# Degree one-hots at twice the rate in the first 25 turns, and the first product's rows scaled and stored in the later turns

## The chip, the cores and the metric

The kernel runs on one core of a Trainium2 chip. The metric is the device time of one execution in microseconds (us), from the runs of the kernel alone. A profiled execution gives a trace with the start and length of every instruction; its own time stands beside the time of the plain runs below, since the working is made on it.

The engines are named as the profile names them: PE is the matrix engine (PEld its weight loads), DVE the vector engine, ACT the scalar engine, POOL the engine that issues the indirect gathers, SP the engine that issues most of the other transfers. Each runs its own instructions in order and waits for semaphores that the others count up.

## The reference, cut to what matters

A graph network layer and a linear-attention layer share their input, and a mixture of experts follows. What the change touches is the graph part:

```python
deg = segment_sum(ones_like(row), row, num_segments=num_nodes)     # row: 100000 edges and 6250 self loops
deg_inv_sqrt = where(deg > 0, rsqrt(maximum(deg, 1e-30)), 0.0)
Lvals = -deg_inv_sqrt[row] * deg_inv_sqrt[col]
Lvals = where(row == col, Lvals + 1.0, Lvals)

def spmm(v):
    return segment_sum(Lvals[:, None] * v[col], row, num_segments=num_nodes)
out = matmul(x, weight[0]) + matmul(spmm(x), weight[1]) + ...      # to order 3: three products
```

The kernel regroups the three products (it applies the weights first, and so starts with `x @ weight[3]`). Each product needs its operand's rows scaled by `deg_inv_sqrt`. The attention part needs two sums over all rows, `KV = sum K v` and `sum K`, before its first query.

## The kernel before, in words

There are 6250 rows of 256 values, cut into 49 tiles of 128 rows (`NT` = 49). The program is a sequence of blocks, with a barrier of all engines between them: a sort of the edges, the first stage (`first_block`), three sparse products (`product_block`, k = 0, 1, 2), the gate, the experts and the end.

**The first stage** runs 49 turns, one a row tile, in loops of two turns (`turns`). In turn t:

- PE multiplies the normalised, transposed tile with three pairs of weight matrices: into the bank `KG` (keys and the order-0 term), `V3` (values and `x @ weight[3]`) and `W12`. Between them it turns the next tile over (`turn_x`) and builds six groups of dense adjacency blocks (`blocks`) from block one-hots. It then adds the tile's part to the attention sums (`kv`, half a bank) and calls `degrees(t)`.
- `degrees(t)` is 2 x 8 small matmuls that count the degrees of 16 columns of edges, from one-hots that DVE makes in `edge_hot(t)`. There are 800 such columns, so it takes 50 calls, the last one (`degrees(NT)`) after the last turn. The one-hots have two buffers.
- DVE evaluates the key function (`t_exp`, `t_k`), writes `t_out`, makes the block one-hots of the next turn (`block_hot`), then the edge one-hots of this one (`edge_hot`), then normalises tile t + 2 (`normalize`).
- ACT computes the exponential, and copies every PE result out of its bank: `keep_xt`, six `keep_blocks`, `t_v`, the tile of `rows_b` (`x @ weight[3]`), `t_term`.
- SP stores four tensors a turn: `xt`, `base`, `term`, `adjacency`.

After the last turn PE ends the accumulation, DVE copies the attention sums into `kv_bd` with 16 small copies, copies the degree counts, and works out `dinv` (the inverse root), `diag` and `back`, with a square root of ACT between.

**The first product** (k = 0) starts behind the barrier. ACT and DVE scale `rows_b` by `dinv` in seven groups of seven tiles (`stage`), and SP stores each group to `u_rows` in DRAM. ACT and DVE then split the first 21 tiles into three bfloat16 parts (`parts_`). When all seven stores have landed, POOL starts the indirect gathers from `u_rows`, ten a turn. PE starts when the parts and the folded attention matrix are there.

Of the kernel before, what the change touches and what calls it, by code (L numbers as in the profile page):

```python
# [7 lines left out]
BF16 = mybir.dt.bfloat16  # L8
# [740 lines left out]

def norm_stats(dve, s, stats, mean, var, rstd, ready, rooted):  # L750
# [14 lines left out]
def first_block(nc, outer, alloc, v):  # L765
# [14 lines left out]
    with ExitStack() as ctx:  # L780
        sb, sem_ = alloc(ctx, "first_")
        sem = lambda n: sem_("l1_" + n)
        hot_loc = sb("hot_loc", [P, 2, GB // 2, P, 2], BF16)
        hot_tile = sb("hot_tile", [P, 2, GB // 2, 2, NT, 2], BF16)
# [17 lines left out]
                                 "hot_made hot_used root_in root_done").split()}  # L802
# [9 lines left out]
        last = lambda t: isinstance(t, int) and t == NT - 1  # L812

        with nc.Block() as block:
            @block.sync
            def _(sp):
# [14 lines left out]
                def turn(t, h):  # L831
# [8 lines left out]
                turns(sp, turn)  # L840
                for h in range(2):
                    for n in ("stored", "out", "term", "adj_out"):
                        sp.wait_ge(S[f"{n}{h}"], 16 * len(range(h, NT, 2)))

            @block.scalar
            def _(act):
# [17 lines left out]

                keep_xt(0, 0)

                def turn(t, h):
# [13 lines left out]
                    act.copy(t_term[:, h, :], W12[:, :]).then_inc(S["termed"], 1)  # L881
                    keep_blocks(t, h, (4, 5))
                turns(act, turn)
                act.wait_ge(S["root_in"], 1)
                act.activation(root_[:, :], root_[:, :], ACT.Sqrt).then_inc(S["root_done"], 1)

            @block.vector
            def _(dve):
# [6 lines left out]
                norm_stats(dve, s, stats, mean[:, :], var[:, :], rstd[:, :], S["var_ready"], S["var_rooted"])  # L895
                dve.wait_ge(S["wts_in"], 16 * 6)
# [5 lines left out]

                def normalize(t, h):
                    wait_past(dve, S["xt"], t - 1)
                    dve.tensor_scalar(t_row[:, h, :], flat_a(t), col(mean, t), col(rstd, t), ALU.subtract, ALU.mult).then_inc(S["norm"], 1)
# [9 lines left out]
                def edge_hot(t):  # L915

                    for h in range(2):
                        c = t * (2 * GB) + h * GB
                        wait_past(dve, S["hot_used"], t * 2 + (h - 1))
                        paired = lambda x: x[e, ds(c, GB)].rearrange("p (i b) -> p i b", b=2).unsqueeze(2)  # L920
                        dve.tensor_tensor(hot_loc[e, h, :, :, :], paired(loc_e).to_broadcast([EP, GB // 2, P, 2]),
                                          lane[e, 0:P, :].unsqueeze(1).to_broadcast([EP, GB // 2, P, 2]), ALU.is_equal
                                          ).then_inc(S["hot_made"], 1)
                        for a, key in enumerate((tile_e, self_e)):
                            dve.tensor_tensor(hot_tile[e, h, :, a, :, :], paired(key).to_broadcast([EP, GB // 2, NT, 2]),
# [1323 lines left out]
```

## Time and profile before

| | us |
|---|---|
| median of 3 runs | 3553.05 |
| lowest and highest | 3552.24 to 3555.16 |
| the profiled execution's own time | 3558.19 |
| its span, first to last instruction | 3556.5 |
| PE busy over the span | 3108.5 (87%) |
| DVE busy | 1694.7 (48%) |
| ACT busy | 819.4 (23%) |
| POOL busy | 1797.5 (51%) |

The program is a chain of stages with a barrier between each two, so the shares above are averages over stages with different limits. The profile is read stage by stage: the slices of the span, then busy time in short stretches, then one turn in order of time, then what an engine waited for. In a row of the timeline the columns are start, length, engine, line and operation, the tensors, how many instructions the row merges, and in brackets the idle time ahead and what ended it.

### The profile page before, as it was taken

To read this page: it belongs to the slowest core of one execution; us is meant where nothing else is said; L and a number is where in the kernel's file an instruction comes from. 1 tells how busy PE (TensorE), PEld (TensorE's weight loads), DVE (VectorE), ACT (ScalarE), POOL (GpSimd) and SP (SyncE) were. 2 spreads that over 40 slices of the span, in tenths; PEclk is the share of its full clock that TensorE was granted. 3 is DMA by queue.
4 is the path that set the end of the run, shared out by engine and by line. 5 is a ranking of instruction groups with operands and counts; after the bars stand their busy time and mean duration, and the time that the engine had idled before them with its cause. 6 is when DMAs were issued, how large, how long until landed. Compare 5 with 4: busy or idle time off the path is not lost. (4 is left out here: it accounts for less than half of the span.)

```text
span 3556.5 us, 64639 instructions
## 1 busy us (share of the span) xinstructions
PE 3108.5 (87%) x22225; PEld 2674.2 (75%) x22225; DVE 1694.7 (48%) x3465; ACT 819.4 (23%) x2114; POOL 1797.5 (51%) x1760
## 2 busy tenths in 40 slices
PE   1834999949999999699999996999999994799985
PEld 1732555528999998588898885899999983699974
DVE  7887777764444444422222223344433336344546
ACT  4302555551000000200011002111111115233332
POOL 1001000007777777467777775566666653455550
PEclk9999999979999999899999998999999997999997
DMA  0022333345655565455555554455555542743336
GB/s 11 1 82 79 141 142 138 138 171 177 189 188 188 187 192 188 128 174 176 180 175 174 178 176 144 143 160 159 161 159 161 159 132 73 256 109 107 108 93 218
DMA packets 270234, 526.01 MB, mean 148 GB/s; under 512 B 45482, under 2 KB 172734, under 8 KB 270100
## 3 DMA queue, kind: packets, MB, share of 16 engines
q1 hardware_dynamic: 173220, 288.17, 23.8%
q0 software_dynamic: 81472, 222.21, 20.3%
q10 hardware_dynamic: 15408, 14.03, 1.9%
q8 instruction: 61, 1.00, 0.1%
q14 instruction: 73, 0.60, 0.1%
HBM read 407.87 MB, written 116.37 MB: 147 GB/s over the span
## 5 line engine op out<-in xcount | busy, mean ns | idle before, releaser
L1261 POOL DMA_INDIRECT prod_rows<-u_rows,cols x1470 | 1496.8, 1018 | 1144.8 <-issue 968.9
L1579 PE MATMUL bank<-prod_parts,prod_adj 128*128 128x256 bf16 x9261 | 1064.1, 273 | 4.4 <-DMA prod_adj<-adjacency 4.3
L1579 PEld LDWEIGHTS bank<-prod_parts,prod_adj 128*128 128x128 bf16 x9261 | 908.9, 98 | 118.9 <-DMA prod_adj<-adjacency 5.1
L1588 PE MATMUL bank<-prod_rows,prod_hot 128*128 128x256 f32 x2940 | 658.8, 379 | 0.0
L1588 PEld LDWEIGHTS bank<-prod_rows,prod_hot 128*128 128x128 f32 x2940 | 551.0, 190 | 71.4
L1482 DVE SCALAR_TENSOR_TENSOR rows_a<-bank,back,prod_term 128x256 f32 (+1 forms) x98 | 47.4, 484 | 543.6 <-PE bank L1588 543.6
L1482 DVE SCALAR_TENSOR_TENSOR rows_b<-bank,back,prod_term 128x256 f32 (+1 forms) x49 | 23.7, 484 | 523.2 <-PE bank L1588 523.2
L1381 DVE TENSOR_TENSOR prod_hot<-locs,iota 128x1280 f32<-128x1280 f32 (+1 forms) x147 | 218.8, 1488 | 10.4 <-issue 5.6
L2087 PEld LDWEIGHTS bank<-expert_col,expert_w_tile 128*128 128x128 f32 x1696 | 199.7, 194 | 7.6 <-issue 5.1
L2087 PE MATMUL bank<-expert_col,expert_w_tile 128*128 128x128 f32 x1696 | 200.9, 277 | 3.1 <-DVE expert_w_tile L2041 1.9
L2096 PE MATMUL bank<-expert_w,expert_hid_t 128*128 x848 | 200.8, 380 | 1.3 <-ACT expert_hid_t L2023 1.3
L1992 POOL DMA_INDIRECT moe_rows<-expert_res,dest x106 | 106.5, 1005 | 127.8 <-DVE expert_res L2058 124.5
L2023 ACT ACTIVATE expert_hid_t<-bank,expert_b 128x128 f32<-128x128 f32 x424 | 121.4, 369 | 212.9 <-PE bank L2087 207.1
L2096 PEld LDWEIGHTS bank<-expert_w,expert_hid_t 128*128 128x128 f32 x848 | 152.8, 190 | 17.9 <-issue 1.5
L1978 POOL DMA_INDIRECT expert_xin<-h_rows,token x110 | 126.0, 1145 | 68.1 <-issue 27.6
L1593 PE MATMUL bank<-prod_t_col,prod_w 128*128 128x128 f32 x784 | 122.5, 280 | 24.7 <-ACT prod_t_mt L1325 24.7
L863 ACT CAST first_made<-bank 128x512 bf16<-128x512 f32 (+1 forms) x294 | 143.6, 547 | 0.0
L2041 DVE COPY expert_w_tile<-expert_w 128x1024 f32 x108 | 80.0, 741 | 99.9 <-PE bank L2087 86.4
L1593 PEld LDWEIGHTS bank<-prod_t_col,prod_w 128*128 128x128 f32 x784 | 105.8, 196 | 25.9 <-issue 25.4
L1309 ACT ACTIVATE prod_u_row<-rows_b,dinv 128x256 f32 (+1 forms) x49 | 25.0, 510 | 429.8 <-DVE rows_b L1482 429.8
L1593 PE MATMUL bank<-prod_t_mt,prod_w 128*128 128x128 f32 x784 | 121.6, 278 | 0.0
L1001 PEld LDWEIGHTS bank<-first_hot_src,first_hot_dst 128*128 128x128 bf16 x1029 | 71.0, 97 | 57.0 <-issue 38.8
(399 smaller groups left out, 3897.3 us busy)
## 6 DMA issues: line engine op xcount, KB each, us to landing
prod_adj<-adjacency SPq DMA_DIRECT2D x147, 672.0 KB, 4.0
adjacency<-first_made SPq DMA_DIRECT2D x49, 672.0 KB, 3.0
prod_rows<-u_rows,cols POOLq DMA_INDIRECT x1470
expert_w<-in_L_ffn_w SPq DMA_DIRECT2D x32, 512.0 KB, 6.9
expert_b<-in_L_ffn_b ACTq DMA_DIRECT2D x106, 128.0 KB
term_rows<-first_t_term SPq DMA_DIRECT2D x49, 256.0 KB, 2.0
prod_t_col<-xt_rows SPq DMA_DIRECT2D x98, 128.0 KB, 2.7
prod_term<-term_rows SPq DMA_DIRECT2D x98, 128.0 KB
```

Source lines behind the costliest of these rows:

```text
L863: act.copy(made[:, h, FROM[g] * P:(FROM[g] + SIZES[g]) * P], BLOCKS[g % 3][:, 0:SIZES[g] * P]).then_inc(S["adj_kept"], 1)
L1261: pool.indirect_dma_start(rows[:, t % 2, i, :], None, u_d[k], bass.IndirectOffsetOnAxis(ap=cols[:, t * WIN + i:t * WIN + i + 1], axis=0)). ...
L1381: dve.tensor_tensor(hot[:, :, :], locs[:, ds(t * WIN, WIN)].unsqueeze(2).to_broadcast([P, WIN, P]), iota[:, 0:P].unsqueeze(1).to_broadcast ...
L1579: ins = pe.matmul(bank[6 + h][:, 0:C], adj[:, h, j * P:(j + 1) * P], parts_[:, j, m, :], start=j == 0 and m == 0, stop=False)
L1588: ins = pe.matmul(bank[6 + h][:, 0:C], hot[:, i, :], rows[:, h, i, :], start=False, stop=i == WIN - 1)
L1593: ins = pe.matmul(out_, lhs(c), rhs(c), start=c == 0, stop=c == n - 1)
L1978: pool.indirect_dma_start(xin[:, t % XS, :], None, v["h_d"], bass.IndirectOffsetOnAxis(ap=token[:, t:t + 1].bitcast(U32), axis=0)).then_in ...
L1992: pool.indirect_dma_start(v["moe_d"], bass.IndirectOffsetOnAxis(ap=dest[:, t:t + 1].bitcast(U32), axis=0), res[:, t % 4, :], None).then_in ...
L2023: act.activation(hid_t[:, t % 2, k, :], bank[2 + t % 2][:, k * P:(k + 1) * P], ACT.Relu, bias=b1[:, ds(x, 1), k:k + 1].rearrange("p a b -> ...
L2041: dve.tensor_copy(w1_tile[:, t % 2, :, :], w1[:, ds(x, 1), :, :].rearrange("p a k f -> p (a k) f")).then_inc(S["w1_kept"], 1)
L2087: ins = pe.matmul(bank[2 + t % 2][:, f * P:(f + 1) * P], w1_tile[:, t % 2, k, f * P:(f + 1) * P], col[:, t % 2, k, :], start=k == 0, stop= ...
L2096: ins = pe.matmul(bank[4 + t % 2][:, 0:C], hid_t[:, t % 2, k, :], w2[:, ds(x, 1), k, :].rearrange("p a f -> p (a f)"), start=k == 0, stop= ...
```

## The change

1. **Degrees in the first half.** `edge_hot` and `degrees` take an argument b, and run for b = 0 and 1 in each of the turns 0 to 24: 32 columns of edges a turn, with four one-hot buffers where there were two. PE runs `degrees(t - 1, b)` a turn later than DVE makes the one-hots, behind the block groups 0, 1 and behind the groups 2, 3, no longer behind `kv`.
2. **Turn 25** (`HALF`): PE closes the accumulation, DVE copies the counts and the half sum of the attention (`kv_half`), PE opens a new accumulation, and DVE and ACT work out `dinv`, `diag`, `back` there.
3. **Turns 26 to 48**: DVE scales two tiles of `rows_b` a turn (`scale_u`) and SP stores both with one more transfer a turn. The last three tiles follow behind the last turn.
4. The normalisation of tile t + 2 moves from DVE to ACT, as an `Identity` activation with scale and bias, ahead of `keep_blocks` 4 and 5.
5. The end of the stage adds `kv_half` in its 16 small operations, and has no degree work. The first product has no scaling, no stores, and POOL does not wait for them.

The diff, cut to its core:

```diff
+HALF = NT // 2 + 1
+def phases(eng, turn):
+    for t in range(2):
+        turn(t, t, True)
+    with eng.Fori(1, HALF // 2) as it:
+        turn(it * 2, 0, True)
+        turn(it * 2 + 1, 1, True)
+    turn(HALF - 1, 0, True)
+    turn(HALF, 1, False)
+    with eng.Fori(HALF // 2 + 1, NT // 2 - 1) as it:
+        turn(it * 2, 0, False)
+        turn(it * 2 + 1, 1, False)
+    for t in range(NT - 3, NT):
+        turn(t, t % 2, False)
...
# SP
+                def store_u(t, h):
+                    n = (t - FIRST_U) * 2
+                    sp.wait_ge(S["u_made"], n + 2)
+                    sp.dma_start(v["u_d"][0].rearrange("(t p) c -> p t c", p=P)[:, ds(n, 2), :], u_row[:, h, :, :]).then_inc(S[f"u_out{h}"], 16)
...
# ACT
+                def normalize(t, h):
+                    wait_past(act, S["xt"], t - 1)
+                    act.sem_inc(S["act_turn"], 1)
+                    act.activation(t_row[:, h, :], flat_a(t), ACT.Identity, scale=col(rstd, t), bias=col(shift, t)).then_inc(S["norm"], 1)
...
+                    if not isinstance(t, int) or t < NT - 2:
+                        normalize(t + 2, h)
                     keep_blocks(t, h, (4, 5))
-                turns(act, turn)
-                act.wait_ge(S["root_in"], 1)
-                act.activation(root_[:, :], root_[:, :], ACT.Sqrt).then_inc(S["root_done"], 1)
+                    if isinstance(t, int) and t == HALF:
+                        act.wait_ge(S["root_in"], 1)
+                        act.activation(root_[:, :], root_[:, :], ACT.Sqrt).then_inc(S["root_done"], 1)
+                phases(act, turn)
...
# DVE
-                def edge_hot(t):
+                def edge_hot(t, b):
                     for h in range(2):
-                        c = t * (2 * GB) + h * GB
-                        wait_past(dve, S["hot_used"], t * 2 + (h - 1))
+                        c = t * (4 * GB) + (2 * b + h) * GB
+                        wait_past(dve, S["hot_used"], t * 4 + (2 * b + h - 3))
...
+                def scale_u(n, h, b):
+                    dve.wait_ge(S["w3kept"], n + 1)
+                    dve.sem_inc(S["dsteps2"], 1)
+                    dve.tensor_scalar(u_row[:, h, b, :], flat_b(n), col(dinv, n), None, ALU.mult).then_inc(S["u_made"], 1)
...
-                    edge_hot(t)
-                    if not isinstance(t, int) or t < NT - 2:
-                        normalize(t + 2, h)
+                    if first:
+                        for b in range(2):
+                            edge_hot(t, b)
+                    elif isinstance(t, int) and t == HALF:
+                        finish_degrees()
+                    else:
+                        n = (t - FIRST_U) * 2
+                        wait_past(dve, S[f"u_out{h}"], (t - (FIRST_U + h)) * 8)
+                        for b in range(2):
+                            scale_u(n + b, h, b)
+                phases(dve, turn)
+                for i, t in enumerate(LEFT):
+                    h = (i // 2 + 1) % 2
+                    dve.wait_ge(S[f"u_out{h}"], 16 * len(range(FIRST_U + h, NT, 2)))
+                    scale_u(t, h, i % 2)
...
# PE
                     blocks(t, h, (0, 1))
+                    if counting and past(t, 1):
+                        degrees(t - 1, 0)
...
                     blocks(t, h, (2, 3))
+                    if counting and past(t, 1):
+                        degrees(t - 1, 1)
+                        if not first:
+                            pe.matmul(sums, zeros[:, :], wkg[:, 0, 0:CK * (P + 1) + 2 * NT], start=False, stop=True).then_inc(S["counted"], 1)
...
                     blocks(t, h, (4, 5))
+                    if isinstance(t, int) and t == HALF:
+                        pe.wait_ge(S["degs_kept"], 1)
+                        pe.matmul(kv, zeros[:, :], wkg[:, 0, 0:CK * (P + 1)], start=True, stop=False)
...
-                    degrees(t)
-                turns(pe, turn)
-                degrees(NT)
```

How the order moves. **PE, inside the loop of the first stage**, from a turn's third product to the next turn's first. `first_w` is the weight pair of `W12`, `first_wkg` that of `KG`, `first_hot_src` the block one-hots, `first_hot_tile` the edge one-hots. Before:

```order
L990 MATMUL bank<-first_w,first_t_col 128x512 x2
L694 REGISTER_ALU
L1001 MATMUL bank<-first_hot_src,first_hot_dst 128x128 x4
L694 REGISTER_ALU
L1001 MATMUL bank<-first_hot_src,first_hot_dst 128x128 x3
L1035 MATMUL bank<-first_t_v,first_t_k 128x129 x2
L1009 MATMUL bank<-first_hot_tile,first_hot_loc 128x98 x8
L1007 REGISTER_ALU
L1009 MATMUL bank<-first_hot_tile,first_hot_loc 128x98 x8
L990 MATMUL bank<-first_wkg,first_t_col 128x512 x2
```

Now, in the loop of the later turns:

```order
L1054 MATMUL bank<-first_w,first_t_col 128x512 x2
L694 REGISTER_ALU
L1065 MATMUL bank<-first_hot_src,first_hot_dst 128x128 x4
L694 REGISTER_ALU
L1065 MATMUL bank<-first_hot_src,first_hot_dst 128x128 x3
L1111 MATMUL bank<-first_t_v,first_t_k 128x129 x2
L1054 MATMUL bank<-first_wkg,first_t_col 128x512 x2
```

The 16 edge matmuls between the attention sum (`first_t_v,first_t_k`) and the next `KG` product are gone from this place. In the loop of the first turns they stand behind the block groups instead:

```order
L1065 MATMUL bank<-first_hot_src,first_hot_dst 128x128 x3
L1072 ISA
L1074 MATMUL bank<-first_hot_tile,first_hot_loc 128x98 x8
L1072 REGISTER_ALU
L1074 MATMUL bank<-first_hot_tile,first_hot_loc 128x98 x8
L1054 MATMUL bank<-first_wv,first_t_col 128x512 x2
...
L1074 MATMUL bank<-first_hot_tile,first_hot_loc 128x98 x8
L1072 REGISTER_ALU
L1074 MATMUL bank<-first_hot_tile,first_hot_loc 128x98 x8
L1054 MATMUL bank<-first_w,first_t_col 128x512 x2
```

Each of the two batches is 16 matmuls and stands between block matmuls and a wide product.

**ACT, from the square root in turn 25 into the loop of the later turns.** Before, the square root stood behind the last turn, and the stage scaling followed:

```order
L885 ACTIVATE root<-root 128x49
L814 UNCONDITIONAL_BRANCH
L1265 UNCONDITIONAL_BRANCH
L1273 ACTIVATE prod_rows<-rows_b,dinv 128x256 x28
L1283 ACTIVATE prod_parts<-rows_b,dinv 128x256 x2
L1281 CAST prod_parts<-prod_hot 128x256
```

Now:

```order
L900 CAST first_made<-bank 128x512
L900 CAST first_made<-bank 128x384
L932 ACT_TABLE_LOAD
L932 ACTIVATE root<-root 128x49
L763 UNCONDITIONAL_BRANCH
L763 ISA
L914 ACT_TABLE_LOAD
L914 ACTIVATE first_t_exp<-first_t_exp 128x256
L888 REGISTER_ALU
L694 REGISTER_ALU
L891 COPY first_t_col<-bank 128x256
```

The load of the exponential's table stands inside the loop, behind its branch row, so it runs once in each pass of two turns; the 28 scaling activations are gone from the product.

## Rows read from the trace of the kernel before

**Rows 1.** the page: busy tenths of PE in 40 equal slices of the span.

```profile
PE   1834999949999999699999996999999994799985
```

**Rows 2.** stretches: length; busy PE, PEld, DVE, ACT, POOL; clock, DMA share, GB/s.

```profile
650.00:700.00 50.00, 47.35 (x320) 28.36 (x319) 36.26 (x77) 25.62 (x62) 0.00 (x0) 1.00 0.35 140
...
750.00:800.00 50.00, 1.69 (x4) 0.29 (x2) 27.25 (x91) 27.25 (x71) 8.32 (x8) 0.50 0.57 189
...
850.00:900.00 50.00, 50.00 (x366) 44.96 (x364) 21.83 (x33) 4.12 (x10) 38.41 (x39) 1.00 0.60 190
```

**Rows 3.** the timeline of one turn of the first stage, 339.46 to 348.04 us.

```profile
339.46 1.94 PE L990 MATMUL bank<-first_wkg,first_t_col 128*128 128x512 f32 x4
...
342.47 0.97 ACT L863 CAST first_made<-bank 128x512 bf16<-128x512 f32 x2
...
343.63 0.56 PE L1001 MATMUL bank<-first_hot_src,first_hot_dst 128*128 128x128 bf16 x7
...
345.22 0.68 DVE L921 TENSOR_TENSOR first_hot_loc<-loc_e,lane 125x1024 bf16<-125x1024 bf16 x1
...
346.70 0.54 PE L1009 MATMUL bank<-first_hot_tile,first_hot_loc 125*128 125x98 bf16 x8
...
347.24 0.35 DVE L925 TENSOR_TENSOR first_hot_tile<-self_e,lane 125x392 bf16<-125x392 bf16 x1
347.52 0.41 DVE L905 TENSOR_SCALAR first_t_row<-rows_a,mean,rstd 128x256 f32 x1
...
347.65 0.55 PE L1009 MATMUL bank<-first_hot_tile,first_hot_loc 125*128 125x98 bf16 x8 [0.42 <-DVE first_hot_tile L925]
...
348.04 1.94 PE L990 MATMUL bank<-first_wkg,first_t_col 128*128 128x512 f32 x4
...
350.02 0.42 DVE L936 TENSOR_SCALAR first_t_exp<-bank 128x256 f32<-128x256 f32 x1 [2.10 <-PE bank L990]
...
350.48 0.42 ACT L869 ACTIVATE first_t_exp<-first_t_exp 128x256 f32<-128x256 f32 x1 [2.92 <-DVE first_t_exp L936]
```

**Rows 4.** what PE waited for in the first stage: us in total, times, longest.

```profile
PE bank L1009 <- DVE first_hot_tile L925: 21.5, 50, 1.0
```

**Rows 5.** the timeline behind the last turn, to the first product.

```profile
745.80 0.66 PE L1035 MATMUL bank<-first_t_v,first_t_k 128*128 128x129 f32 x4
...
747.18 0.33 SPq L839 DMA_DIRECT2D adjacency<-first_made  x1
...
749.70 1.31 PE L1041 MATMUL bank<-first_wkg,first_zeros 128*128 128x356 f32 x2
751.12 0.18 DVE L960 COPY kv_bd<-bank 32x32 f32<-32x32 f32 x1 [1.87 <-PE bank L1041]
...
754.40 0.26 DVE L962 COPY degs<-bank 128x98 f32<-128x98 f32 x1
...
756.70 0.41 DVE L973 TENSOR_SCALAR back<-dinv 128x49 f32<-128x49 f32 x2
758.26 2.90 ACT L1273 ACTIVATE prod_rows<-rows_b,dinv 128x256 f32<-128x256 f32 x7 [3.04 <-PEq L121]
...
782.53 0.89 ACT L1283 ACTIVATE prod_parts<-rows_b,dinv 128x256 bf16<-128x256 f32 x2
...
803.10 2.07 PE L1593 MATMUL bank<-prod_t_col,prod_wq 128*128 128x128 f32 x8 [0.84 <-DVEq L1466]
```

**Rows 6.** DMA issues of the first stage: KB each, median us to landing.

```profile
adjacency<-first_made SPq DMA_DIRECT2D x49, 672.0 KB, 3.0
term_rows<-first_t_term SPq DMA_DIRECT2D x49, 256.0 KB, 2.0
```

**Rows 7.** the timeline of ACT at the second product's start.

```profile
1468.04 1.28 ACT L1277 ACT_TABLE_LOAD   x1 [4.63 <-PEq L121]
1469.97 0.24 ACT L1277 ACTIVATE var<-var 128x49 f32<-128x49 f32 x1 [0.65 <-DVEq L760]
```

**Rows 8.** the timeline of DVE there, at its first tile from DRAM.

```profile
1478.31 0.43 DVE L1403 TENSOR_SCALAR prod_t_row<-prod_m_in,mean,rstd 128x256 f32<-128x256 f32 x1 [7.59 <-DMA prod_m_in<-m_rows]
```

More of the change, by code:

```diff
@@ L801, in first_block @@
                                  "block_hot adj_made adj_kept adj_out0 adj_out1 "
-                                 "hot_made hot_used root_in root_done").split()}
+                                 "hot_made hot_used root_in root_done counted degs_kept u_made u_out0 u_out1 dsteps2").split()}
+        shift = v["shift1"]
+        FIRST_U = HALF + 1
+        LEFT = range(2 * (NT - FIRST_U), NT)
         e = slice(0, EP)
@@ L839, in turn @@
                     sp.dma_start(adj_d[:, ds(t * (KD * P), KD * P)], made[:, h, :]).then_inc(S[f"adj_out{h}"], 16)
-                turns(sp, turn)
+                    if not isinstance(t, int) and not first or isinstance(t, int) and t >= FIRST_U:
+                        store_u(t, h)
+                phases(sp, turn)
+                for i, t in enumerate(LEFT):
+                    sp.wait_ge(S["u_made"], t + 1)
+                    sp.dma_start(rowtile(v["u_d"][0], t), u_row[:, (i // 2 + 1) % 2, i % 2, :]).then_inc(S[f"u_out{(i // 2 + 1) % 2}"], 16)
                 for h in range(2):
@@ L843, in _ @@
                         sp.wait_ge(S[f"{n}{h}"], 16 * len(range(h, NT, 2)))
+                    sp.wait_ge(S[f"u_out{h}"], 16 * (len(range(FIRST_U + h, NT, 2)) + len([i for i in range(len(LEFT)) if (i // 2 + 1) % 2 == h])))
             @block.scalar
@@ L1066, in product_block @@
         extra_cols, extra_locs, extra_tiles = sb("extra_cols", [P, G], U32), sb("extra_locs", [P, G], BF16), sb("extra_tiles", [1, G], I32)
-        BY_DVE = range(1, NG, 2)
         RING = WIN * P // C
         rest = hot[:, :, :].rearrange("p g r -> p (g r)").rearrange("p (t c) -> p t c", c=C)
-        stage = [rows[:, 0, 0:GU, :], rows[:, 1, 0:GU, :]]
         if k < 2:
@@ L1266, in _ @@
             def _(act):
-                if k == 0:
-                    for g in range(0, NG, 2):
-                        if g >= 2:
-                            act.wait_ge(S[f"first_out{g % 2}"], 16 * (g // 2))
-                        for i in range(GU):
-                            t = g * GU + i
-                            act.activation(stage[g % 2][:, i, :], cur[:, t, :], ACT.Copy, scale=dinv[:, t:t + 1]).then_inc(S["u_by_act"], 1)
-                else:
+                if k:
                     var_ = var if k == 1 else h2_var
```

100 lines of the change are left out of this document (45 added, 55 removed).

## The prediction

> **What bounds the kernel now.** I read the slices of the page first [rows 1]: PE is at nine tenths or more nearly everywhere from the fifth slice on. The ninth slice reads 4; it is where the first stage ends and the first product begins, and the change is about that hole and the stage ahead of it, slices five to eight. Then the stretches [rows 2]: in the first stage PE is busy 47.35 of 50 us at full clock (1.00), with DVE at 36.26 and ACT at 25.62; in the hole PE is busy 1.69 of 50, and its clock stands at 0.50; in the product PE is busy all of the 50 us while DMA has a share of 0.60 at 190 GB/s.
>
> Then one turn [rows 3]. It takes 348.04 - 339.46 = 8.58 us. All that is not edge matmul takes 346.70 - 339.46 = 7.24. The remaining 1.34 is two batches of 8 edge matmuls with a gap of 0.42 between them, in which PE waits for the last edge one-hots of DVE. The waits say that it is so in every turn: 50 times, 21.5 us in all [rows 4]. DVE for its part idles 2.10 us until PE's next `KG` product is there. So a turn is bound by a ring: PE's `KG`, DVE's list up to the second set of one-hots, PE's second batch. Neither engine is full.
>
> Last the hole [rows 5]. From the last attention sum (745.80) to the end of DVE's small operations (756.70 + 0.41 = 757.11) are 11.3 us; the stage scaling and its stores run from 758.26 to 782.53, when ACT is free for the parts; PE's first product matmul starts at 803.10.
>
> **The change, part by part.** The sum is made on the profiled execution (3558.19 us, of which the span is 3556.5) and then taken off the median 3553.05; the profiled run lies 0.14% above it.
>
> *Edge work leaves the ring.* PE now does degrees(t - 1) in turn t, from one-hots made a turn earlier, so the 0.42 has no cause. Behind 48 turns 1.34 us goes: -64.3. Put back are 25 x 4 = 100 batches of 8. One costs between 0.39 (from the second batch's start at 347.65 to the next product at 348.04) and 0.54 (the length of a row, its tail included); bf16 matmuls between other bf16 matmuls are nearest to the first, I take 0.40: +40.0 (39 to 54). A turn of the first 25 comes to 7.24 + 4 x 0.40 = 8.84, one of the later turns to 7.24. Together **-24.3** (-25 to -10).
>
> *What covers it.* DVE gets two more sets of one-hots. Two sets take 347.52 - 345.22 = 2.30 [rows 3], the normalisation it gives up 0.41, the turn grows by 0.26, so its idle time falls from 2.10 to 2.10 - 2.30 + 0.41 + 0.26 = 0.47 us. That is little, but it is left; if it goes, DVE sets the turn. The four buffers don't bind: a set waits for the batch four sets back, which PE finishes early in the same turn. In the later turns two scalings (0.41 each) replace two sets, and DVE idles 2.8 us even at 7.24.
>
> ACT gets the normalisation. It idles 2.92 us ahead of each exponential [rows 3]. An activation with a scale takes between 2.90 / 7 = 0.41 and 0.89 / 2 = 0.45 [rows 5]; no row has scale and bias from SBUF on this size, so up to 0.6 is open, I take 0.45. In the later turns that leaves 2.92 - 1.34 - 0.45 = 1.13 us. The order of instructions shows one thing that the diff does not: a table load stands inside the second loop, once in each pass of two turns, ten in all. A load is 1.28 us [rows 7], 0.15 more than the idle time. The exponential comes 0.15 late in even turns. Behind it stand the group copies: group 0 is out by 342.47 + 0.97 / 2 = 342.96, and PE's group 3, which needs its bank, is the last three of the seven matmuls from 343.63, so about 343.86 [rows 3]: 0.9 us of room. I put the load at **0** (0 to +4).
>
> *DMA.* Nothing is added but the moved 49 tiles: one more store of 256 KB a turn in the later turns, behind `adjacency` in SP's list; behind it waits the next turn's `xt` store, whose buffer ACT needs back only two turns later. A turn's stores are 672 + 256 + 128 + 128 = 1184 KB [rows 6], with this 1440 KB in 7.24 us, 204 GB/s. The product moves 190 at a share of 0.60 with PE fully busy [rows 2]. Cost nothing; up to 0.2 us a turn if stores came back late.
>
> *Turn 25.* PE gets two clearing products, of 356 and 258 columns. The only row of the first is 1.31 us, in the stretch where the clock falls from 1.00 to 0.50 [rows 2, 5]; scaled by columns from the 512-column product at full clock (1.94 for four matmuls, here two each [rows 3]) both are 1.94 / 2 x (356 + 258) / 512 = 1.2 us (at most 2.3). DVE waits for `counted`, with the next turn's t_exp queued behind it; PE waits for `degs_kept`, but two products later, so that is hidden. ACT takes the root only behind its last group copy and a 1.28 load, and loads again for the next exponential. DVE's small operations behind it are 757.11 - 754.40 = 2.7 us long now [rows 5], root included. I get t_exp of turn 26 about 2.3 us late, the exponential 1.3 later still, and the copy of group 0 that PE's group 3 waits for 1.5 us late. **+2.7** (+1.2 to +6).
>
> *The end of the stage.* Now 11.3 us. Gone are two degree batches, the rest of the edge one-hots and the 2.7 us. New is a wait: DVE scales the last tile only when the last pair store has landed, and the 16 additions to `kv_bd` (751.12 to 754.40, 3.3 us) are queued behind. That store is issued behind `adjacency`, 1.4 + 0.35 us after the last attention sum starts; such stores land 2.0 to 3.0 us after issue [rows 6], and it has 672 KB ahead of it. So landing at 3.7 to 5.4, one scaling 0.41, then 3.3: 7.4 to 9.1 us in place of 11.3. **-2.8** (-3.9 to -2.2).
>
> *The product's start.* The parts start at once: 782.53 - 758.26 = **-24.3**. The 803.10 - 782.53 = 20.6 us from there to PE's first matmul stay. POOL begins its gathers at once, which is off the path: PE uses them only at the end of its turn 0. Behind the barrier POOL's list holds only gathers, SP's only the loads that PE and DVE need.
>
> *The stage's start.* One more small DVE operation: **+0.2**.
>
> Sum: -24.3 + 2.7 - 2.8 - 24.3 + 0.2 = **-48.5 us**. On the profiled run 3558.2 becomes 3509.7, on the median 3553.05 becomes **3504.5**.
>
> **Rivals.**
>
> *ACT binds the later turns.* For it: 1.13 us of room, and a load of 1.28. A load followed by a wait of its own, or a slow normalisation, makes the exponential late by more than 0.9, and PE's group 3 waits for the copy. If the exponential is 1.5 late in even turns, PE loses 0.45 to 0.6 in each of ten: +5; if 0.75 us in all 23 turns, +17: 3509 to 3522. Against it: at the second product's start a load ends at 1469.32, and the next activation starts 0.65 later, held by DVE [rows 7]. The Trainium skill (ScalarE: Activation LUTs, What ACT_TABLE_LOAD costs) puts a switch of tables at 1.28 us plus a drain of 1.38. The first part is this trace's, for the second these 0.65 us have no room; by the page the loop would give the +5.
>
> *DVE binds the first 25 turns.* Its 0.47 us rests on sets that start 1.15 apart. If the four buffers' waits break the overlap and a set costs its three lengths in full, 0.68 + 0.35 + 0.35 = 1.38 [rows 3], DVE's turn is 8.84 - 0.47 + 4 x 0.23 = 9.29, and 24 turns lose 0.45: 3515.
>
> *The product's start is held by transfers.* Gathers, two adjacency tiles and the weights now start together. At the second product's start, where they do, DVE waited 7.59 us for one tile [rows 8]. Here the first need is 20.6 us away, so it is covered by a factor of two. If not, up to 8 us: 3512.
>
> *The edge work was not what the ring cost.* If another wait takes the place of the 0.42 and the later turns stay near 8.58, what is left is the hole: -24.3 - 2.8 + 2.7 + 0.2 + 25 x 0.26 = -17.7: 3535. Against it: no other wait of PE has a place in the stage.
>
> *Slower.* The same DVE list in the first 25 turns, far worse: to lose the 48.5 a turn must pass 8.84 + 48.5 / 25 = 10.8 us, so a set must cost more than 1.75 where it costs 1.15. At 2.0 it is +25: 3578. Only a new interlock between `hot_used` and `hot_made` would do that; PE's batch needs sets one turn old, so I see none.
>
> **Chances.** Forecast 0.68, ACT 0.12, DVE 0.08, transfers 0.05, no gain in the turns 0.04, slower 0.03. The low ends of all open terms together give 3500, the high ends 3526; the range 3497 to 3522 takes 0.1% more below and leaves out the last of the high ends, since all would have to meet, and holds the first four cases. A measurement of this kernel can tell about 0.2% (7 us) from no change; all cases but the last are faster by more: faster 0.96, within 0.01, slower 0.03.
>
> **What would show it.** The profile of the changed kernel should have: turns of 8.8 to 9.0 and 7.2 to 7.4 us; no wait of PE for edge one-hots; DVE idling about 0.5 us ahead of t_exp in the first turns; a PE wait of one to two microseconds for a group copy in turn 26 and hardly any later; 7 to 9 us from the last attention sum to DVE's last operation; the parts about 1 us behind that, and PE's first product matmul 20 to 21 us behind the parts' start, with POOL long at work. A first turn above 9.2, a later turn above 7.6, or a wait of the parts or of PE for a transfer there would break it.

## The result, and the profile after

The changed kernel takes 3498.46 us in the median of three runs (3498.32 to 3500.19), against 3553.05 before: a ratio of 0.9847, 95% interval 0.9824 to 0.9869. That is 54.6 us less, where 48.5 less (3504.5 us) was predicted. Run again beside later experiments it took 3499.78 (ratio 0.9853, interval 0.9838 to 0.9868). The profiled execution took 3498.32 us, and its span is 3496.4.

First the page's busy tenths of PE, then busy time in four stretches (length; busy PE, PEld, DVE, ACT, POOL; clock, DMA share, GB/s): first turns, later turns, the hole, the first product.

```profile
PE   1843999969999999699999995999999994899985
```

```profile
400.00:450.00 50.00, 50.00 (x413) 32.13 (x412) 48.07 (x104) 29.21 (x71) 0.00 (x0) 1.00 0.38 146
620.00:670.00 50.00, 50.00 (x273) 28.20 (x272) 29.68 (x57) 39.83 (x88) 0.00 (x0) 1.00 0.54 205
700.00:750.00 50.00, 23.24 (x117) 14.15 (x116) 29.29 (x85) 26.69 (x69) 18.10 (x17) 0.69 0.53 180
800.00:850.00 50.00, 50.00 (x381) 45.12 (x380) 24.62 (x36) 4.68 (x11) 38.72 (x38) 1.00 0.59 184
```

Against [rows 2], PE is now busy for all of the 50 us in the first stage, where it was busy for 47.35. DVE has gone from 36.26 to 48.07 in the first turns and is nearly full; in the later turns it has 29.68, and ACT has risen to 39.83. The product runs as it did: PE full, DMA at 0.59 with 184 GB/s.

What PE waited for in the first stage (us in total, times, longest), and then the timeline of PE in one first and one later turn:

```profile
PE bank L1065 <- ACT first_made L900: 1.8, 1, 1.8
PE bank L1054 <- ACT first_t_col L891: 0.5, 1, 0.5
```

```profile
478.06 1.88 PE L1054 MATMUL bank<-first_wkg,first_t_col 128*128 128x512 f32 x4
...
480.40 0.91 PE L1074 MATMUL bank<-first_hot_tile,first_hot_loc 125*128 125x98 bf16 x16
...
486.26 0.66 PE L1111 MATMUL bank<-first_t_v,first_t_k 128*128 128x129 f32 x4
486.76 1.45 PE L1054 MATMUL bank<-first_wkg,first_t_col 128*128 128x512 f32 x3
...
622.42 1.88 PE L1054 MATMUL bank<-first_wkg,first_t_col 128*128 128x512 f32 x4
...
629.60 1.88 PE L1054 MATMUL bank<-first_wkg,first_t_col 128*128 128x512 f32 x4
```

The 50 waits for edge one-hots of [rows 4] are gone. A first turn takes 486.76 - 478.06 = 8.70 us, a later one 629.60 - 622.42 = 7.18, and from turn 1 on all turns of a kind agree to 0.01. The predicted lengths were 8.84 and 7.24. A batch of eight edge matmuls costs (8.70 - 7.18) / 4 = 0.38 us, where 0.40 was taken.

The timeline in turns 25 and 26, where the degrees are finished:

```profile
544.98 0.83 PE L1100 MATMUL bank<-first_wkg,first_zeros 128*128 128x356 f32 x2
...
549.62 1.28 ACT L932 ACT_TABLE_LOAD   x1
550.91 0.25 ACT L932 ACTIVATE root<-root 128x49 f32<-128x49 f32 x1
551.18 1.28 ACT L914 ACT_TABLE_LOAD   x1
...
552.63 0.41 DVE L997 TENSOR_SCALAR back<-dinv 128x49 f32<-128x49 f32 x2
553.27 0.42 DVE L1004 TENSOR_SCALAR first_t_exp<-bank 128x256 f32<-128x256 f32 x1 [0.22 <-DVE back L997]
...
554.94 0.35 PE L1065 MATMUL bank<-first_hot_src,first_hot_dst 128*128 128x128 bf16 x3 [1.75 <-ACT first_made L900]
```

These two turns take 9.73 and 9.11, together 2.96 us more than 8.70 + 7.18. The one stall, 1.75 us, is PE's group 3 waiting for ACT's copy of group 0, as predicted, behind the late `t_exp`. ACT's second table load is over at 552.46, before `t_exp` starts, so it adds nothing of its own.

The end of the stage and the product's start, in the timeline; they answer to [rows 5]:

```profile
715.04 0.66 PE L1111 MATMUL bank<-first_t_v,first_t_k 128*128 128x129 f32 x4
...
716.80 0.45 SPq L860 DMA_DIRECT2D u_rows<-first_u_row  x1
...
720.41 0.35 DVE L979 TENSOR_SCALAR first_u_row<-rows_b,dinv 128x256 f32<-128x256 f32 x1 [4.30 <-DMA u_rows<-first_u_row]
720.68 0.17 DVE L1036 TENSOR_TENSOR kv_bd<-bank,first_kv_half 32x32 f32<-32x32 f32 x1
...
723.76 0.17 DVE L1037 TENSOR_TENSOR kv_bd<-bank,first_kv_half 32x1 f32<-32x1 f32 x1
725.10 0.91 ACT L1338 ACTIVATE prod_parts<-rows_b,dinv 128x256 bf16<-128x256 f32 x2 [8.70 <-PEq L121]
...
745.63 2.07 PE L1641 MATMUL bank<-prod_t_col,prod_wq 128*128 128x128 f32 x8 [0.84 <-DVEq L1514]
```

From the last attention sum to DVE's last addition are 8.89 us (11.31 before). DVE's last scaling starts 3.6 us after the issue of the store that it waits for. ACT's parts start 1.17 behind the additions, and PE's first matmul of the product 20.53 behind that (20.57 before). The 24.3 us of scaling and storing are gone in full.

Up to this matmul the account, in profiled executions, is this:

| | predicted | measured |
|---|---|---|
| start of the first `KG` product | +0.2 | +0.98 |
| the 48 steps from `KG` to `KG`, turns 25 and 26 included | -21.6 | -31.7 |
| last attention sum to the end of DVE's work | -2.8 | -2.4 |
| the product's start | -24.3 | -24.3 |
| sum | -48.5 | -57.5 |

That is 803.10 - 745.63 = 57.5 us ahead, more than the 54.6 of the plain runs. Something behind this point takes time back, and nothing in the prediction speaks of it. The last but one group of experiments below gives the cause. (The spans of the two profiled executions can't show it: they differ by 60.1 us, since from the gate's first matmul to the end the execution before took 616.1 us, and all twelve other traces of this case, the kernel before with idle instructions added among them, took 606 to 611 there.)

### The profile page after: what moved, and what is told of

Its sections match the earlier page's. It is cut to its first block and busy times, and to the rows that moved or that the text cites. A ratio compares the mean times of both kernels' runs of the same rounds, so it can differ in the third digit from the quotient of the medians.

```text
span 3496.4 us, 64840 instructions
## 1 busy us (share of the span) xinstructions
PE 3090.0 (88%) x22229; PEld 2670.1 (76%) x22229; DVE 1685.0 (48%) x3446; ACT 843.3 (24%) x2144; POOL 1803.1 (52%) x1760
## 3 DMA queue, kind: packets, MB, share of 16 engines
q1 hardware_dynamic: 173524, 288.17, 24.3%
```

## The experiments

**Was it the ring, and what did it cost?** Two kernels answer from both sides: the kernel before with the edge matmuls' place alone changed, and the changed kernel with that place undone.

```diff
 # e1_ring_cut, against the kernel before (four one-hot buffers besides)
                     blocks(t, h, (0, 1))
+                    if past(t, 1):
+                        degrees(t - 1, 1 - h, (0,))
...
                     blocks(t, h, (2, 3))
+                    if past(t, 1):
+                        degrees(t - 1, 1 - h, (1,))
...
-                    degrees(t)
```

> The kernel before with one part of the change alone: four one-hot buffers, and PE runs degrees(t - 1) in turn t, its first batch behind block groups 0, 1 and its second behind groups 2, 3. The rate stays at two batches a turn, and the scaling, the normalisation and the product's start stay where they were. The theory (the ring PE, DVE, PE set the turn, and each pass through PE's loop cost 0.24 us because PE stood idle in that ring): every turn is 7.18 + 2 x 0.38 = 7.94 us, no longer in two lengths, so 48 x (8.70 - 7.94) = 36.6 us less than before, 3514 to 3518 us. First rival (the loop's crossing is a cost of its own and stays): 24 x 0.24 = 5.8 us more, turns alternating between 7.94 and 8.18, 3520 to 3524. Second rival (the gain of the change in the stage comes from emptying the later turns of edge work, not from the place of that work): the turns stay at 8.6 to 8.8, 3548 to 3553.

Measured: 3515.84 us (3514.68 to 3519.73), ratio 0.9897, interval 0.9881 to 0.9914. The turns are 7.95 and 7.97 us, and PE waits for no one-hot. So the place of these matmuls alone gives 36 us, two thirds of the whole. The two more buffers that it needs give nothing by themselves: in the turns of the kernel before, DVE has no wait for a free one-hot buffer. The turn agrees with 7.18 + 2 x 0.38 = 7.94, and the first rival's 0.24 us at each pass of the loop is not there.

```diff
 # e2_in_ring, against the changed kernel
-                    if counting and past(t, 1):
-                        degrees(t - 1, 0)
...
-                        degrees(t - 1, 1)
...
                     ins.then_inc(S["sum"], 1)
+                    if first:
+                        degrees(t, 0)
+                        degrees(t, 1)
                 phases(pe, turn)
```

> The changed kernel with its edge matmuls put back where they stood before, behind the attention sums of the same turn, at the doubled rate (four batches a turn in the first 25 turns); all else as in the changed kernel. The ring theory: the turn is KG to t_exp's start 1.98, DVE's work to the edge sets 3.8, four sets 4.6, the last batch 0.4, so about 10.7 us against the 8.70 of the changed kernel, 25 x 2.0 = 51 us more, 3547 to 3551 us, and PE waits for DVE's one-hots in each of the 25 turns. Rival (doubling the rate with early stores is the gain, the place doesn't matter): 3498 to 3502.

Measured: 3572.18 us (3569.66 to 3576.26), ratio 1.0053, interval 1.0036 to 1.007. It is slower than the kernel before, and 72 to 74 us slower than the changed one in its two sets of runs, not 51. The sign and the mechanism are the ring's, but the price was short by some 22 us. The timeline of PE and DVE in two turns, and busy time in two stretches, show what came on top:

```profile
404.35 1.94 PE L1054 MATMUL bank<-first_wkg,first_t_col 128*128 128x512 f32 x4
...
412.55 0.55 PE L1074 MATMUL bank<-first_hot_tile,first_hot_loc 125*128 125x98 bf16 x8 [0.41 <-DVE first_hot_tile L971]
...
413.70 0.55 PE L1074 MATMUL bank<-first_hot_tile,first_hot_loc 125*128 125x98 bf16 x8 [0.59 <-DVE first_hot_tile L971]
...
414.85 0.55 PE L1074 MATMUL bank<-first_hot_tile,first_hot_loc 125*128 125x98 bf16 x8 [0.60 <-DVE first_hot_tile L971]
...
415.45 3.65 PE L1054 MATMUL bank<-first_wkg,first_t_col 128*128 128x512 f32 x4
...
419.13 0.42 DVE L1004 TENSOR_SCALAR first_t_exp<-bank 128x256 f32<-128x256 f32 x1 [4.35 <-PE bank L1054]
```

```profile
400.00:450.00 50.00, 42.62 (x311) 25.39 (x308) 36.32 (x81) 21.97 (x52) 0.00 (x0) 0.93 0.27 102
415.50:418.90 3.40, 3.40 (x4) 1.26 (x5) 0.00 (x0) 0.00 (x0) 0.00 (x0) 0.50 0.01 5
```

PE waits three times at the end of each turn. The turn without more is 404.35 to 415.45, 11.1 us (10.7 expected). But in the next one the same four `KG` matmuls take 3.65 us in place of 1.94. The granted clock of just these microseconds is 0.50, the lower of TensorE's two levels (1.2 GHz for 2.4); over 50 us it is 0.93. `KG` heads the ring, so the whole turn waits on it: nine of the turns 1 to 24 are 12.4 to 12.8 us long, the others 10.9 to 11.1 (turn 0 is long too, and turn 25 has the slow `KG`). The kernel before waits once a turn in the same place, and its clock in that stage reads 1.00 [rows 2].

```diff
 # e7_pe_loop4, against the kernel before
-                turns(pe, turn)
+                turn(0, 0)
+                turn(1, 1)
+                turn(2, 0)
+                turn(3, 1)
+                with pe.Fori(1, NT // 4) as it:
+                    for i in range(4):
+                        turn(it * 4 + i, i % 2)
+                turn(NT - 1, 0)
```

> The kernel before with PE's loop over four turns a pass in place of two; the other engines keep their loops of two. If the 0.24 us by which every second turn of the kernel before is longer is PE's own crossing of its loop, three of four turns are 8.58 and one is 8.82, and the 49 turns take 12 x 0.24 = 2.9 us less. If it is DVE's crossing (DVE is in the ring too), turns go on alternating 8.58 and 8.82, and nothing changes.

Measured: one run, 3547.49 us beside 3552.13 (3550.16 to 3556.66). The trace decides better than one time. The `KG` products, one row of each turn:

```profile
401.17 1.94 PE L990 MATMUL bank<-first_wkg,first_t_col 128*128 128x512 f32 x4
...
409.75 1.94 PE L990 MATMUL bank<-first_wkg,first_t_col 128*128 128x512 f32 x4
...
418.34 1.94 PE L990 MATMUL bank<-first_wkg,first_t_col 128*128 128x512 f32 x4
...
427.14 1.96 PE L990 MATMUL bank<-first_wkg,first_t_col 128*128 128x512 f32 x4
```

The next one in the timeline of the kernel before, behind the 339.46 and 348.04 of [rows 3]:

```profile
356.86 1.95 PE L990 MATMUL bank<-first_wkg,first_t_col 128*128 128x512 f32 x4
```

Three turns of four are now 8.58 to 8.60 us and every fourth is 8.80 to 8.82. Before, every second one was 8.78 to 8.82. So the extra 0.2 is PE's own passage through its loop's end. In these kernels it costs only where PE waits in the ring: the changed kernel's turns of a kind and those of e1 are one length to 0.02 us, though PE passes the same loop ends.

**How near is DVE to setting the first turns?**

```diff
 # e6_norm_dve, against the changed kernel: normalize(t + 2, h) back on DVE
-                    act.activation(t_row[:, h, :], flat_a(t), ACT.Identity, scale=col(rstd, t), bias=col(shift, t)).then_inc(S["norm"], 1)
+                    dve.tensor_scalar(t_row[:, h, :], flat_a(t), col(mean, t), col(rstd, t), ALU.subtract, ALU.mult).then_inc(S["norm"], 1)
```

> The changed kernel with the normalisation of tile t + 2 put back on DVE, at the end of its list. In the changed kernel DVE idles 0.24 us ahead of t_exp in the first turns. If DVE is that near to setting the turn, 0.35 to 0.41 us of work more makes each of the first 25 turns 0.1 to 0.2 us longer (8.8 to 8.9), 2.5 to 4 us in all, and the later turns stay at 7.18: 3501 to 3503 us. Rival (0.24 is no margin of DVE's but time that the handshake needs anyway): each of the 25 turns grows by the whole 0.35 to 0.41, 9 to 10 us, 3507 to 3509. Third case (DVE's sets can slide against PE by a turn): no change, 3498.

Measured: 3503.68 us (3500.57 to 3507.23). First turns alternate between 8.70 and 9.10, 0.20 more in the mean. The timeline of PE and DVE there:

```profile
404.77 0.44 PE L1047 MATMUL bank<-ident,first_t_row 128*128 128x128 f32 x2 [0.18 <-DVE first_t_row L945]
...
413.74 0.42 DVE L1000 TENSOR_SCALAR first_t_exp<-bank 128x256 f32<-128x256 f32 x1 [0.32 <-PE bank L1052]
```

DVE idles once in two turns and PE waits once: both are at their limit. The turns fit the first case (0.1 to 0.2 each), but turn 1 lost another 1.9 us waiting for its normalised tile, and turns 25 and 26 lost 1.2: 7.4 us up to the product's first matmul. The whole is only 3.9 to 5.2 us above the changed kernel, since e6 does not have the loss of some 5 us that is traced below. So the normalisation on ACT is a needed part of the change.

**Does ACT bind the later turns?** Turns 26 and 27 are written out, which takes the table load out of the loop; then a kernel with two loads in every second turn.

```diff
 # e3_load_out, against the changed kernel
     turn(HALF, 1, False)
-    with eng.Fori(HALF // 2 + 1, NT // 2 - 1) as it:
+    turn(HALF + 1, 0, False)
+    turn(HALF + 2, 1, False)
+    with eng.Fori(HALF // 2 + 2, NT // 2 - 1) as it:
 # e8_two_loads, besides
                     keep_blocks(t, h, (4, 5))
+                    if not isinstance(t, int) and not first and h == 0:
+                        act.activation(var[:, 0:1], var[:, 0:1], ACT.Sqrt)
```

> The changed kernel with turns 26 and 27 written out ahead of the second loop, so that ScalarE's table for the exponential is loaded once behind the root and no longer at the head of each pass. If the load hides in ScalarE's idle time, as the changed kernel's trace shows (the exponential starts 0.01 us behind the load, and no wait of PE follows), the later turns stay at 7.18 us and the time at 3498 to 3499. If a load also costs a drain of its own that reaches PE, ten of them go and the time falls by up to 5 us, to 3493.

> The kernel with turns 26 and 27 written out, and in it one small square root on ScalarE (one column of a buffer that nothing reads any more) at the end of every even turn of the second loop, nine passes. It brings two table loads in a row, 2 x 1.28 us, and about 0.2 us of its own, 2.8 in all, where the changed kernel has one load of 1.28. It measures ScalarE's room in a turn. ScalarE idles 1.04 us ahead of the exponential, and the copy that PE's group 3 waits for is out 0.89 us ahead of it. By that working the exponential comes 1.75 late and PE stalls 0.85 in one turn of two: 9 x 0.85 = 7.7 us more, 3504 to 3508. Rival one (ScalarE's idle time of the whole turn, 1.04 + 0.38 + 0.75 = 2.17, is the room): 0.6 us more in one turn of two, 5 to 6 us. Rival two (PE has more room than that, since the other engines slide): nothing, 3498. Rival three (each switch has a drain of 1.4 as well): 2.8 more each, 30 us and more, 3528.

Measured: e3 3492.90 us (3491.10 to 3494.12), e8 3504.51 (3504.02 to 3505.46). The e3 time is that of its rival, the drain. Its trace says otherwise: the later turns are 7.18 us as before, and the product's first matmul starts at 746.70, not earlier than in the changed kernel (745.63; turn 0 was 1.5 us longer in that execution). All of the gain lies behind it. In e8 the turns with two loads are 8.23 us, 1.05 more, nine times. ACT and PE there:

```profile
650.37 1.28 ACT L933 ACT_TABLE_LOAD   x1
651.66 0.20 ACT L933 ACTIVATE var<-var 128x1 f32<-128x1 f32 x1
651.87 1.28 ACT L916 ACT_TABLE_LOAD   x1
653.17 0.42 ACT L916 ACTIVATE first_t_exp<-first_t_exp 128x256 f32<-128x256 f32 x1
...
654.38 0.35 PE L1069 MATMUL bank<-first_hot_src,first_hot_dst 128*128 128x128 bf16 x3 [0.87 <-ACT first_made L902]
```

The stall at PE's group 3 is 0.87 us where 0.85 was worked out from a room of 0.89; the other 0.18 of the longer turn no row names. So ACT has about 0.9 us of room in a later turn past its 1.04 of idle time, and one load is well inside both. Each activation starts 0.01 to 0.02 us behind the load. The Trainium skill (ScalarE: Activation LUTs, What ACT_TABLE_LOAD costs) has 1.28 us for a load, which the trace shows, and 1.38 of drain on top for every switch, which it does not. As a number the time fell into the expected 3504 to 3508, but from two errors that cancel: its base was e3's 3492.9, and it lost 11.6 us and not 7.7. Nine times 1.05 are 9.4 of these; the other 2 are of the size by which single executions differ (from the gate on, e8's trace took 2.6 us more than e3's).

**Where did e3 gain 5.6 us?** Counted from the product's first matmul to the first one of the gate's block, the changed kernel needs 2142.7 us, the kernel before 2137.3 and e3 2137.5. Compared step by step, most of the difference arises at the starts of products two and three, where PE waits for ACT's first `prod_t_mt`. These are the rows of that group (last columns: idle ahead, and what ended it) of the kernel before, the changed one and e3, one after the other:

```profile
L1325 ACT ACTIVATE prod_t_mt<-bank,prod_b1c,prod_g1c 128x128 f32<-128x128 f32 x98 | 39.0, 447 | 6.1 <-issue 6.1
```

```profile
L1380 ACT ACTIVATE prod_t_mt<-bank,prod_b1c,prod_g1c 128x128 f32<-128x128 f32 x98 | 39.0, 447 | 10.3 <-issue 10.3
```

```profile
L1382 ACT ACTIVATE prod_t_mt<-bank,prod_b1c,prod_g1c 128x128 f32<-128x128 f32 x98 | 38.9, 446 | 6.1 <-issue 6.1
```

"issue" is time in which nothing that the profile shows was waited for. ACT has the same instructions there in all three; what differs is how many stand ahead of them in its code: by my count 111 more than before in the changed kernel, 34 more than that in e3. Two kernels move the code and nothing else:

```diff
 # e9_after_padded: n = 34 in the changed kernel; e10_before_padded: n = 111 in the kernel before
+                for _ in range(n):
+                    act.sem_inc(S["pad"], 1)
                 act.wait_ge(S["var_ready"], 1)
```

> The changed kernel once more, unchanged, beside the next two. 3497 to 3500 us, with ScalarE idle 5.3 and 4.9 us ahead of its first prod_t_mt operation in the second and third product, for nothing that the profile names.

> The changed kernel with 34 instructions more on ScalarE that only count up a semaphore nobody waits for, where it waits 25 us at the first stage's start. Nothing else differs, but everything behind in ScalarE's code stands 34 places later, as in e3_load_out. That run came out 5.6 us below the changed kernel, with no gain up to the product's first matmul; what differed was that ScalarE idled 3.0 and 3.1 us in place of 5.3 and 4.9 ahead of its first prod_t_mt operation in products two and three, with PE waiting on it. If the place of the code makes this, the padded kernel idles 3.0 there too and takes 3492.5 to 3494.5 us. If it came from the loop that e3_load_out rearranged, or from chance between executions, nothing changes: 3497 to 3500.

> The kernel before with 111 such counting instructions at the same spot, so that ScalarE's code of the products stands where it stands in the changed kernel. If the place alone makes it, ScalarE now idles about 5 us ahead of its first prod_t_mt operation in products two and three, where the kernel before idled 3.0 and 3.1, and the time is 4 to 6 us above the kernel before, 3556 to 3559. If not, no change (the 111 instructions lie in 25 us of waiting): 3551 to 3554.

Measured: the changed kernel again 3499.78 us (3498.78 to 3500.77), with 34 idle instructions more 3494.67 (3493.64 to 3496.35); the kernel before 3553.01 (3549.55 to 3558.26, 15 runs), with 111 more 3559.20, ratio 1.0019, interval 1.001 to 1.0028. In timelines of ACT at the second product of the changed kernel, of e9 and of e10:

```profile
1441.32 0.81 ACT L1380 ACTIVATE prod_t_mt<-bank,prod_b1c,prod_g1c 128x128 f32<-128x128 f32 x2 [5.32 <-issue]
```

```profile
1440.82 0.81 ACT L1382 ACTIVATE prod_t_mt<-bank,prod_b1c,prod_g1c 128x128 f32<-128x128 f32 x2 [3.06 <-issue]
```

```profile
1500.03 0.81 ACT L1327 ACTIVATE prod_t_mt<-bank,prod_b1c,prod_g1c 128x128 f32<-128x128 f32 x2 [5.39 <-issue]
```

More instructions made one kernel 5.1 us faster and the other 6.2 slower, with the idle time going along: 3.0 to 3.1 us against 4.9 to 5.7, twice in each execution. Over both products the idle time is 4.7 us less of the 5.1 and 4.4 more of the 6.2; the rest is not placed. (e6 has other counts of ACT instructions too, idles 3.0 and 2.9 there, and so shows only a part of its 7.4 us.) This is shown: the change costs some 5 us by where it leaves ACT's later code, and e3's gain was that. What inside the chip makes the 2 us of each product is not shown. The Trainium skill (Runtime: NRT & Kernel Launch, Instruction fetch mechanics) says that code is brought in by blocks and that a taken branch out of the blocks at hand waits for a fetch. ACT does pass over skipped branches just ahead of this operation, and the trace has a row for each of the two: from the first to the next instruction are 0.43 us in the kernel before, in e3 and in e9, and 2.26 to 2.53 in the changed kernel, run again too, and in e10; the second takes 2.2 to 2.8 in all of them. (In e6 the first is the slow one, and the second takes 0.16.) So the 2 us are one more slow branch, and the rows are consistent with the page, though none of them shows a fetch.

**The end of the stage, and the best version.**

```diff
 # e4_own_buffer, against the changed kernel
                 for i, t in enumerate(LEFT):
-                    h = (i // 2 + 1) % 2
-                    dve.wait_ge(S[f"u_out{h}"], 16 * len(range(FIRST_U + h, NT, 2)))
-                    scale_u(t, h, i % 2)
+                    dve.wait_ge(S["w3kept"], t + 1)
+                    dve.sem_inc(S["dsteps2"], 1)
+                    dve.tensor_scalar(u_left[:, i, :], flat_b(t), col(dinv, t), None, ALU.mult).then_inc(S["u_made"], 1)
 # e5_all: e3 and e4 together; SP, ahead of the last term and adjacency stores; DVE, behind the block one-hots
+                    if last(t):
+                        store_u(t, h)
+                        left()
...
+                        if isinstance(t, int) and t == FIRST_U:
+                            finish_roots()
```

> The changed kernel with a buffer of its own for the last three tiles of u_row, so that VectorE scales them without waiting for the pair store. If that wait sets the stage's end, VectorE's 16 additions start behind kv_end, at about 1.1 us from the last attention sum's start, and end 4.4 us from it in place of 8.89; what then ends the stage is the landing of the last store, some 3 us behind its issue at 3.3, about 6.5. Gain 2.0 to 2.5 us: 3496. Rival (the block's end is bound by the stores in either case, so the wait of VectorE cost nothing): no change, 3498.5.

> An attempt at a version that beats both: the changed kernel with turns 26 and 27 written out, the own buffer for the last three tiles, their stores and the last pair store issued ahead of the last term and adjacency stores, and VectorE's work on the roots moved from turn 25 to turn 26 behind the block one-hots. Expected: 3 to 4 us off the end of the stage (VectorE's additions end 4.4 us from the last attention sum, the last store lands at about 4.5), and the stall of PE in turn 26 shorter by 1.2 (the exponential waits for ScalarE's two loads and no longer for VectorE's list): 4 to 5.5 us less than the changed kernel, 3493 to 3495. Rival (the stores move the wait elsewhere, the loads are what holds turn 26): 3496 to 3498.

Measured: e4 3495.19 us (3494.79 to 3498.07), e5 3488.85 (3488.29 to 3493.06), ratio 0.982, interval 0.9807 to 0.9834. In e4, the timeline of PE, SP and DVE at the stage's end, and of PE at the product's start:

```profile
715.30 0.66 PE L1112 MATMUL bank<-first_t_v,first_t_k 128*128 128x129 f32 x4
...
717.55 2.40 SPq L877 DMA_DIRECT2D u_rows<-first_u_left  x3
...
719.60 0.17 DVE L1038 TENSOR_TENSOR kv_bd<-bank,first_kv_half 32x1 f32<-32x1 f32 x1
722.94 0.39 SPq L1215 DMA_DIRECT2D prod_wq<-in_L_mix_Wq  x1
```

```profile
743.48 2.08 PE L1642 MATMUL bank<-prod_t_col,prod_wq 128*128 128x128 f32 x8 [0.84 <-DVEq L1515]
```

The additions end 4.5 us from the last attention sum, and the next block starts 3.2 behind them, where it was 1.2: now the last stores hold the end. From the last attention sum to the product's first matmul 2.4 us are gained, as expected (the medians differ by 3.3 to 4.6). In e5 the stores go ahead, the product's first matmul comes 26.2 us behind the last attention sum (30.6 in the changed kernel, 28.2 in e4), and turn 26 is 7.85 us long, 1.26 less. With turn 0's variation that is 5.6 us up to this matmul. The 5 us of ACT's code place, which e5 shares with e3 (it idles 3.0 and 2.9 us), come on top: together nearly the 9.6 to 10.9 us by which e5 is below the two sets of runs of the changed kernel. It came out below the expected 3493 to 3495 because of these 5 us, which the expectation did not have. It beats both kernels.

## Why the prediction was right, and where it missed

- **The ring.** Shown from both sides: e1 has 36 us of the gain with no other part of the change, e2 loses 72 to 74 with only that undone (at the doubled rate, so with three waits a turn, and with the clock's share in it). The rival that the turns would not shrink is dead.
- **The step that missed** is the term "edge work leaves the ring", -24.3 with bounds -25 to -10. With turns 25 and 26 taken out it measured about -34.7, beyond its better bound. Both turn lengths came out below the stated 8.8 to 9.0 and 7.2 to 7.4. Of the 10 us missed, 5.1 are the 47 turns of before that averaged 8.69 and not the 8.58 of the one turn in [rows 3]; e7 shows that the difference is PE's passage through its loop, which costs only while PE waits in the ring. I had read one short turn and set it against new turns of the same kind. Another 2.8 are 7.18 for 7.24 (47 times), where the `KG` product is 1.88 us long and no longer the 1.94 that it was behind PE's wait; 2.0 are 0.38 for 0.40 (100 batches), and 0.4 is turn 0.
- **Turns 25 and 26**: +2.96 for +2.7, with the stall where it was put. In part this is luck, since the steps to it don't fit: `t_exp` was to come 2.3 us late and the exponential 1.3 later still, which with 0.9 of room would be a stall of 2.7, not the 1.5 in the sum. In the trace `t_exp` is some 2.7 late, and the exponential starts 0.45 behind it (553.72), as in every first turn: the load was already done.
- **DVE's cover**: 0.24 us of idle time was left, not 0.47. Of the difference 0.14 is the shorter turn (8.70 for 8.84), and 0.09 that the normalisation had held DVE for only 0.32 us from its start to the next operation's (e6), not for its whole length of 0.41. e6 shows how little that is: with the normalisation back, both engines are at the limit. The rival that DVE binds did not come, but it was 0.24 us away and not 0.47.
- **ACT and the table load**: cost 0, as put, though the normalisation takes 0.50 and not 0.45 and the exponential of an even turn starts 0.27 late and not 0.15. The room of 0.9 us was worked out right, and e8 measured the stall past it to 0.02 us. The rival with a drain is refuted by the rows of e8.
- **The end of the stage**: -2.4 for -2.8, with the wait for the store as named (it ended at 5.4, the late end of the 3.7 to 5.4 put); e4 takes it away for 2.4 more.
- **The product's start**: -24.3 exactly, and neither gathers nor weights held it. That rival is dead.
- **The stage's start**: +0.98 for +0.2. Some 0.6 of this stands ahead of anything that the change touches: the stage's first load is issued at 291.04 and not at 290.42, and at 290.57 in the changed kernel run again, so it differs by execution.
- **Not in the prediction at all**: about 5 us lost at the starts of products two and three by the place of ACT's code. No rival came near it. Without it the kernel would have been at 3494, below the range's low end of 3497. So it is partly luck that the whole agrees: a missed gain of 10 and a missed loss of 5 have opposite signs. The sum of what was measured, -57.5 + 5.4 = -52.1, leaves 1 to 2.5 us of the plain runs' 53.2 to 54.6 without a cause that I can name; single executions of one kernel differ by as much.

## What to carry to other kernels

Where two engines wait for each other in a ring, moving one operation to a place a turn later can be worth the whole wait and more, since small costs that are hidden on a busy engine (a loop's end) are paid in full while it waits. Read several turns, not one, before a turn's length goes into a sum: a difference between odd and even turns is itself a term. And when a comparison comes out a few microseconds from its theory, find the place in the trace before believing it: e3 hit its rival's number to 0.1 us for a reason that had nothing to do with it, and a pad of idle instructions told the two apart.

## What the runs showed of the hardware

- The position of an engine's code changed the time. At the same instructions behind two skipped branches ACT idles 3.0 us or 4.9 to 5.7 us, by 34 or 111 instructions that ran more than a thousand microseconds earlier: one of the branches takes 0.43 us or 2.3 to 2.5.
- With three waits of 0.4 to 0.6 us at each turn's end, TensorE's granted clock fell to 0.50 behind ten of 25 turn ends (`KG` 3.65 us for 1.94); with one wait of 0.42 a turn it stayed at 1.00.
- A loop's end cost PE 0.2 us where it waited once a turn, and nothing to be seen (0.02 us at most) where its turns had no wait.
- An `Identity` activation with scale and bias from SBUF on 128x256 is 0.60 us long, and the next starts 0.50 behind it.
